# A six-layer graph network on one core: the next layer's weights are loaded in the third-last quad of a layer instead of its second and third

### Which function is being tuned?

```python
h = relu(layernorm(x))
for i in range(3):                       # layers 0, 1, 2
    agg = segment_sum(h[src], dst) / max(count, 1)
    y = agg @ W_l[i].T + h @ W_r[i].T + b[i]
    h = relu(layernorm(y) * ln_g[i] + ln_b[i]) + h
x = x + h
h = relu(layernorm(x))
for l in range(3):                       # layers 3, 4, 5
    neigh = segment_sum(h[src], dst) / max(count, 1)
    h = h @ Ws_self[l] + neigh @ Ws_neigh[l] + bs[l]
    if l != 2: h = relu(h)
out = x + h
```

### Which lines change?

The eight loads of the next layer's weights were issued one a tile, ahead of the tile's X load, in quads 1 and 2. They are now issued two a tile in quad 17 (`NQ - 3`). SyncE's wait for the present layer's weights to be done (`w_low`), which keeps `wraw` from being overwritten early, moves from before quad 1 to before quad 17. The last layer loads no further weights and stays as it was.

```diff
-                if l < L - 1:
-                    sp.wait_ge(w_low, 8 * (l + 1))
-
-                def quad(q, part=None):
+
+                def quad(q, loads=False):
                     for j in range(QUAD):
-                        if part is not None:
-                            load_weights(l + 1, part + j)
+                        if loads:
+                            load_weights(l + 1, 2 * j)
+                            load_weights(l + 1, 2 * j + 1)
                         if l:
                             load_tile(l, q + 1, j)
...
                 if l < L - 1:
-                    for q in (1, 2):
-                        quad(q, QUAD * (q - 1))
-                with sp.Fori(3 if l < L - 1 else 1, NQ - 1) as q:
-                    quad(q)
+                    with sp.Fori(1, NQ - 3) as q:
+                        quad(q)
+                    sp.wait_ge(w_low, 8 * (l + 1))
+                    quad(NQ - 3, True)
+                    quad(NQ - 2)
+                else:
+                    with sp.Fori(1, NQ - 1) as q:
+                        quad(q)
```

### What did one profiled run look like?

How to read it: one execution, slowest core, us unless ns; L and a number is a source line. 1 busy time by engine, 2 the same in 40 slices (tenths; PEclk the granted TensorE clock), 3 DMA queues, 4 the chain that set the end, 5 groups by cost and what they waited for, 6 DMA issues and landing times.

```text
span 2610.0 us, 49790 instructions
## 1 busy us (share of the span) xinstructions
PE 2293.1 (88%) x11146; PEld 1861.1 (71%) x11147; DVE 1674.8 (64%) x3240; ACT 1198.1 (46%) x2510; POOL 1028.4 (39%) x1217
## 2 busy tenths in 40 slices
PE   1152999999899998888999799999899999899998
PEld 1151777787787887666788678888688888677786
DVE  6881898577898777888777644444444444655454
ACT  3440555444665554888777533333333333212222
POOL 0185675665644321485654310311400310373533
PEclk9965999999999999999999899999999999999999
DMA  7751675443755542899888664643754644696653
GB/s 257 267 186 55 183 196 146 122 127 111 208 172 153 138 134 93 220 291 272 227 212 202 181 209 164 158 135 104 191 185 150 160 120 113 205 300 208 171 163 108
DMA packets 215586, 456.64 MB, mean 175 GB/s; under 512 B 29919, under 2 KB 31575, under 8 KB 210402
## 3 DMA queue, kind: packets, MB, share of 16 engines
q1 hardware_dynamic: 153042, 310.02, 35.2%
q0 software_dynamic: 62480, 145.96, 25.5%
HBM read 287.44 MB, written 168.92 MB: 175 GB/s over the span
## 4 chain that ended last, share of the span: by engine, by line
PE 62%; issue 9%; DVE 8%; DMA 7%; POOL 5%; ACT 4%; POOLq 1%; SPq 1%; DVEq 1%; ACTq 0%
PE bank L1071 18%; PE bank L1073 18%; PE bank L1072 18%; PE bank L1038 6%; POOL ntab L509 3%; DMA X<-h 3%; PE bank L1064 3%; DVE work L1717 2%; DVE work L1759 1%; DVE work L1722 1%; DMA X<-in_x 1%; DVE xlo L1706 1%; DMA X<-h,gstage 1%; ACT work L1229 1%; ACT work L1239 1%
## 5 line engine op out<-in xcount | busy, mean ns | idle before, releaser
L1071 PE MATMUL bank<-W,xhi 128*128 128x512 f32 x1920 | 808.6, 421 | 5.6 <-DVE xlo L1706 5.6
L1072 PE MATMUL bank<-W,xhi 128*128 128x512 f32 x1920 | 764.4, 398 | 0.0
L1073 PE MATMUL bank<-W,xlo 128*128 128x512 f32 x1920 | 764.0, 398 | 0.0
L1200 ACT CAST xhi<-bank 128x512 fp32r<-128x512 f32 x480 | 281.2, 586 | 731.5 <-PE bank L1038 726.7
L1759 DVE TENSOR_TENSOR work<-bank,bias 128x512 f32<-128x512 f32 x480 | 331.2, 690 | 396.3 <-PE bank L1073 389.3
L1706 DVE TENSOR_TENSOR xlo<-bank,xhi 128x512 fp32r<-128x512 f32 x480 | 330.2, 688 | 227.0 <-ACT xhi L1200 223.5
L664 POOL DMA_INDIRECT G<-h,stage_i x192 | 211.1, 1100 | 643.0 <-DVE V L1793 579.8
L1073 PEld LDWEIGHTS bank<-W,xlo 128*128 128x128 f32 x1920 | 365.1, 190 | 88.3
L1071 PEld LDWEIGHTS bank<-W,xhi 128*128 128x128 f32 x1920 | 366.3, 191 | 75.7 <-DVE xlo L1706 6.7
L1072 PEld LDWEIGHTS bank<-W,xhi 128*128 128x128 f32 x1920 | 367.1, 191 | 65.6
L1038 PE MATMUL bank<-ident,X 128*128 128x128 f32 x1920 | 294.2, 276 | 127.9 <-DMA X<-h,gstage 58.5
(11 more groups left out here) (248 smaller groups left out, 2828.4 us busy)
## 6 DMA issues: line engine op xcount, KB each, us to landing
h<-OUT SPq DMA_DIRECT2D x400, 256.0 KB, 3.8
X<-h SPq DMA_DIRECT2D x400, 256.0 KB, 3.9
x<-Y SPq DMA_DIRECT2D x80, 256.0 KB
XR<-x SPq DMA_DIRECT2D x80, 256.0 KB, 2.8
X<-in_x SPq DMA_DIRECT2D x10, 1024.0 KB
XR<-in_x SPq DMA_DIRECT2D x10, 1024.0 KB
h<-G SPq DMA_DIRECT2D x10, 1024.0 KB, 4.8
h<-OUT SPq DMA_DIRECT2D x10, 1024.0 KB, 4.8
```

The lines of the kernel that those rows point to most:

```text
L1071: mm(h, hi[:, c, :], W[:, w, c, :], start=first and c == 0, stop=False, skip_group_check=True)
L1072: mm(h, hi[:, c, :], W[:, w + 1, c, :], start=False, stop=False, skip_group_check=True)
L1073: last = mm(h, lo[:, c, :], W[:, w, c, :], start=False, stop=final and c == KC - 1, skip_group_check=True)
L1200: nc.scalar.copy(xhi[:, j % 2, :, :].rearrange("p c k -> p (c k)"), psT[j % 2][:, :]).then_inc(xhi_ready, 1)
```

### How fast was the old version?

| | before |
|---|---|
| median of 3 runs | 2614.0 us (2611.24 to 2615.02) |
| profiled execution, its own time | 2612.05 us |
| its span | 2610.0 us |
| TensorE busy | 2293.1 us (88%) |
| VectorE busy | 1674.8 us (64%) |
| ScalarE busy | 1198.1 us (46%) |
| GpSimd busy | 1028.4 us (39%) |
| bytes moved by DMA | 456.64 MB, 175 GB/s in the mean |
| TensorE's wait for X<-h (loads by SyncE) | 28.3 us in 31 waits |

### What was expected?

TensorE was taken to set the pace in most of each layer, with the DMA engines too at its head. Gains of 3.5, 2.5 and 0.5 us, less 0.5 us, made 6.0 off 2614.0: 2608.0 us, range 2602.5 to 2613.0.

### Faster or slower?

New time over old: 0.9978, so close to no change.

Over 20 runs of each kernel the changed one takes 2607.25 us in the median and the one before 2613.2 us. The ratio is 0.9978, with a 95% interval of 0.9968 to 0.9987: faster by 0.22%, or 5.8 us (0.0022 x 2613.2). The profiled execution took 2606.52 us, with a span of 2604.4 us.

A forecast was written before the change was run, and what follows sets the result against it.

The forecast's parts named there:

- Only what TensorE waits for comes back: At layer heads: 2.1 MB moved out is 7 us of DMA time a layer, but only TensorE's waits can return.
- Layer 2, 3.5 us forecast: Third layer's light quads: TensorE waits 4.8 us for X, VectorE leaves 4.0 us at most; gain taken as 3.5 us.
- Layers 3 and 4, 2.5 us forecast: Fourth and fifth layers: TensorE's waits are 1.2 and 1.8 us; gain taken as 2.5 of the 3.0 us.
- Layers 0 and 1, 0.5 us forecast: First two layers: a gain of about 0.5 us together.
- The cost at the new place, 0.5 us forecast, in the third layer: Third-last quad: weights lift the third layer's DMA share to about 1.1 for one quad; 0.5 us charged for late gathers.
- The way to the other side: Heavy quads' gathers queue behind weight pieces; TensorE waits some 3 us in each of five layers, about 2625 us; slower 0.07.

### Why was the prediction right, and where its terms were off?

**The main cause.** The 2.1 MB of the next layer's weights were loaded at the head of each layer, beside loads of X for which TensorE was waiting, and now they land where TensorE is nearly always busy: its waits for X fell from 28.3 to 18.6 us. That 256 KB copies of the same weights at the old place, with the real loads left in the third-last quad, took all of the gain away shows this: 2613.29 us, 1.0001 of the time before. The same copies cut to 16 of 128 rows, in the same order of instructions, left the whole gain: 2606.7 us, 0.9977. So it is neither the issues and waits of SyncE nor the new place in itself, but the data moved at the old one.

The Trainium skill, in "DMA: Bandwidth & Descriptors", section "Issuing engines are not separate DMA queues", says that transfers started by SyncE, ScalarE or GpSimd all run on the same 16 DMA engines and interleave. The traces agree: a look-up by GpSimd in layer 0 was waited for 4.8 us instead of 2.1 us when SyncE's weight loads were landing (the rows are below). In quads 1 and 2 of layer 4 SyncE's loads and stores and GpSimd's gathers together kept the DMA engines at a share of 0.98 and 282 GB/s before the change and 0.83 and 226 GB/s after it.

Before:

```profile
1870.30:1898.40 28.10, 26.28 (x130) 20.97 (x129) 10.99 (x16) 9.21 (x16) 10.59 (x12) 1.00 0.98 282
```

After:

```profile
1864.20:1890.50 26.30, 26.07 (x131) 21.10 (x130) 11.07 (x17) 9.40 (x16) 9.98 (x12) 1.00 0.83 226
```

In these two quads TensorE does the same work in 28.1 us and in 26.3 us.

**The time.** 2608.0 us was forecast and 2607.25 us measured. The forecast started from 2614.0 us, and 20 runs of the kernel before put it at 2613.2, so the gain was 6.0 us against 5.8. This nearness is in part luck, since the terms were off in both directions. The measured 0.22% has an interval of 0.13% to 0.32%, so on which side of 0.2% the gain lies is not settled either.

**Only what TensorE waits for comes back.** Right as a bound. At about 300 GB/s the bytes are 7 us of DMA time in each of five layers, 35 us in all; 5.8 us were gained, and the waits for X had fallen by 9.7. In layer 1 of the kernel before, the last weight loads were issued at 700.8 us, and from 690 to 720 us the DMA share was 1.06, yet TensorE was busy for all 30 us; that layer took 344.1 us from its quad 0 to its quad 19 before the change and after it. Two thirds of this stretch:

```profile
700.00:720.00 20.00, 20.00 (x100) 16.39 (x100) 19.71 (x38) 12.54 (x31) 10.00 (x9) 1.00 1.06 320
```

**Layer 2, 3.5 us forecast.** It gave 2.3 us: from its quad 0 to its quad 19 it took 385.7 us with loads or copies of 256 KB in its quads 1 and 2, and 383.4 us without, each the mean of three profiled executions of different kernels. The forecast bounded it by the 4.0 us in which VectorE was idle in 40 us of the head, and took nearly all of that. ScalarE was the tighter bound for these 40 us: it was busy for 18.34 and 19.57 of 20 us there, which leaves 2.1 us. The waits show what else took from the gain: in about 135 us at the layer's head TensorE waited 6.0 us less for X and 3.7 us more for VectorE's `xlo`.

The place was off too. Quads 1 to 3, in which nearly all of those 40 us lie, with their 4.8 us of waits, gave back 0.6 us (46.9 to 46.3 us, means of the same executions); quads 4 to 8, the first of which begins 19 us after the last weight load was issued, gave 1.5 us (88.6 to 87.1). The forecast left out the waits there, 18.0 us from 1120 to 1200 us before the change. How the lateness of quads 1 to 3 reaches quads 4 to 8 is not shown.

**Layers 3 and 4, 2.5 us forecast.** They gave 1.0 and 2.3 us, 3.3 in all, as means over three executions with the loads at their heads and three without. The forecast took the waits for X in one trace, 1.2 and 1.8 us, as a bound and 2.5 of these 3.0. For that trace the bound was fair: its quads 1 and 2 of layer 4 took 28.1 us, 1.8 more than after the change. But the loss differs from one execution to the next: with the old order kept in layers 3 and 4 alone, the same quads took 26.7 us in layer 3 and 29.0 us in layer 4.

**Layers 0 and 1, 0.5 us forecast.** The net was about right, but it is the difference of two larger terms, which the forecast did not name. Layer 0 gained 2.3 us in its quads 1 to 4, where GpSimd gathers X itself, and lost 1.8 us in its quad 16, while the weight loads were landing. The DMA engines were not full in these quads 1 to 4: their share was 0.64 before the change (272.6 to 333.8 us) and 0.57 after it (271.1 to 330.6 us), and TensorE's waits for the gathered X went from 7.4 to 5.3 us. Layer 1, with its share of 1.06, gained nothing. So the DMA share alone does not tell what a load costs.

**The cost at the new place, 0.5 us forecast, in the third layer.** The size and the place of this term were wrong. In layer 2 the DMA share went to 0.98 (about 1.1 was forecast, with a quad of 23 us that takes 25.8), and nothing was lost: quads 16 to 18 take 77.5 us in all six traces. The cost came in layer 0, 1.8 us, with a DMA share of only 0.49 in the quad concerned. Quad 16 of layer 0 before:

```profile
551.60:577.40 25.80, 25.80 (x130) 21.12 (x129) 18.91 (x33) 13.08 (x28) 15.71 (x21) 1.00 0.41 122
```

And after:

```profile
546.80:574.60 27.80, 26.47 (x130) 21.30 (x130) 18.90 (x34) 13.66 (x29) 15.23 (x21) 1.00 0.49 152
```

There GpSimd looks up each quad's node table on the way to its gathers. Its longest wait for that in the quad before the change:

```profile
POOL own_t L591 <- DMA nrow<-node_tab,tstage: 2.1, 1, 2.1
```

And after it:

```profile
POOL own_t L594 <- DMA nrow<-node_tab,tstage: 4.8, 1, 4.8
```

The quad took 27.8 us instead of 25.9. That the loads in layer 0's quad 17, which SyncE issues from 559 us on, while TensorE is in quad 16, bring this cost is shown by six executions of different kernels: 27.5 to 27.9 us in the four with them, 25.8 and 25.9 us in the two without. The longest wait for the look-up goes with it, 3.7 to 4.8 us in the four and 2.1 us in the two; that the cost runs through it was not tried by itself.

**The way to the other side.** Gathers of neighbour rows that queue behind the weights, some 3 us a layer, did not come: TensorE's waits for `V`, the neighbours' part, went from 18.2 to 17.6 us. Nor did any layer start later for want of weights: the wait for the summed weights at the heads was 41.0 us and is 41.2 us. That for their low parts grew from 40.3 to 42.1 us, at the heads of layers 1 and 2, which took no longer for it (41.8 and 41.7 us before, 41.8 and 41.5 us after).

### What carries over to other kernels?

Put a bulk load that is needed late into a stretch where the compute engine is busy throughout; the DMA share alone does not tell such a stretch. Count as gain at most the waits that end on a transfer in and just behind the stretch that it leaves, less what the next engine in line takes, and look at every engine for that bound. Look also for short, dependent look-ups in the stretch where it goes: a chain of them can suffer at a mean share of one half. When such a load must be told from its instruction, put a copy of a fraction of the size in its place, in the same order of instructions.

### What was not expected of the hardware?

An eight times smaller transfer took SyncE as long to issue (0.42 and 0.44 us against 0.47 and 0.45 us in the two tiles compared, 434 against 456 ns in the median of 40), so the issue cost did not follow the size here. And 1.2 us were given back at the head of the last layer in the two traces compared: from the start of layer 4's last quad to the first tile of layer 5 it took 34.0 us before and 35.2 us after. The granted clock came back later in relation to the work: both kernels did their first transposes and products at 1.2 GHz, a clock column of 0.50, and the changed one did more of them so. Two stretches of before, at the restart of TensorE:

```profile
2229.00:2233.00 4.00, 4.00 (x15) 3.33 (x14) 2.20 (x4) 0.87 (x2) 0.00 (x0) 0.67 0.00 0
2233.00:2237.00 4.00, 4.00 (x24) 3.28 (x23) 2.25 (x4) 0.59 (x1) 0.51 (x1) 1.00 0.39 87
```

And of after:

```profile
2221.00:2225.00 4.00, 4.00 (x12) 3.25 (x11) 2.22 (x4) 0.90 (x2) 0.00 (x0) 0.50 0.00 0
2225.00:2229.00 4.00, 4.00 (x18) 3.23 (x17) 1.78 (x3) 0.59 (x1) 0.00 (x0) 0.83 0.24 69
```

Before, the clock column goes from 0.67 to 1.00 in the first two stretches of work; after, from 0.50 to 0.83. Over six executions this head took 34.0, 34.3 and 34.8 us with the loads in layer 4's quads 1 and 2, and 35.2, 35.2 and 34.7 us without. At the head before it (layer 4's) the values were 33.0, 33.6 and 32.4 against 33.7, 33.7 and 32.7 us. So some of the gain may be lost at these two heads, 1.0 us by these means (0.66 and 0.34 before rounding), but the two groups overlap, and no run was made to settle it.
